# Attention plus expert layer on one core: TensorE's pair loop written out, expert rows scattered at six tiles a step

### Which function is being tuned?

```python
x = L0_attn_x
xn = _layernorm(x, axis=-1)
x = x + attn(xn, Wqkv, bqkv, Wproj, bproj) + ffn(xn, w_router, wi, wo)

# attn: att = where(causal, (rope(q) @ rope(k).T) / sqrt(8), -inf); softmax(att) @ v @ Wproj.T + bproj
# ffn:
dispatch, combine = _routing(xg, w_router)       # top 2 of 8 experts, capacity 64 per group
expert_in = einsum('gth,gtec->gech', xg, dispatch)
h = gelu(einsum('gech,ehf->gecf', expert_in, wi))
expert_out = einsum('gecf,efh->gech', h, wo)
out = einsum('gech,gtec->gth', expert_out, combine)
```

### Which lines change?

TensorE's attention is written out for all pairs, from -1 to 16, with constant wait values and addresses. The other engines keep their loops. `sent_until` now counts tiles: the scatters start with pair 3 as before, at six tiles (twelve calls) a pair, and the 64 tiles are out with pair 13; before it was four tiles a pair up to pair 10 and eight from pair 11 to 14.

```diff
 def sent_until(n):
-    return max(0, n - 2) if n < 11 else min(PAIRS, 2 * n - 12)
+    return min(TILES, 6 * (n - 2)) if n > 2 else 0
...
         @block.tensor
...
-            sweep(pe, attend, -1, 3, 13, 17)
+            for n in range(-1, PAIRS + 1):
+                attend(n, n % 2, n // 2)
...
         @block.gpsimd
...
             def attend(n, u, h):
                 add_bias(n, u, h)
-                for t in range(TP * sent_until(n - 1), TP * sent_until(n)):
+                for t in range(sent_until(n - 1), sent_until(n)):
                     for c in range(2):
                         nc.gpsimd.indirect_dma_start(
```

### Where does the old version spend its time?

One profiled execution on the slowest core, in us unless ns is written; L12 is line 12 of the kernel. 1 busy time (PEld: TensorE's weight loads), 2 busy tenths in 40 slices (PEclk: granted clock), 3 DMA queues, 4 the chain that ended last, 5 costly groups with the idle time before them and its releaser, 6 DMA issues.

```text
span 590.6 us, 25480 instructions
## 1 busy us (share of the span) xinstructions
PE 489.3 (83%) x10598; PEld 366.8 (62%) x10598; DVE 358.8 (61%) x730; ACT 313.7 (53%) x528; POOL 304.0 (51%) x293
## 2 busy tenths in 40 slices
PE   4799999679979899789798798888999884979880
PEld 2345455467758778577677677667877762546560
DVE  7988787788957767466576567756777610111110
ACT  3477777325656666466466556646666672432310
POOL 7688888600000782623515416154777764066776
PEclk9899999758999999799799899989999997899995
DMA  4267778612132132122321403213324123255643
GB/s 125 66 190 214 216 206 231 189 34 48 44 83 65 36 100 80 36 72 62 81 67 50 98 22 95 68 33 104 79 58 104 45 58 102 61 129 89 133 49 31
DMA packets 81942, 53.90 MB, mean 91 GB/s; under 512 B 12301, under 2 KB 78431, under 8 KB 80240
## 3 DMA queue, kind: packets, MB, share of 16 engines
q1 hardware_dynamic: 73136, 48.02, 31.0%
q0 software_dynamic: 8704, 4.32, 5.6%
HBM read 28.80 MB, written 29.95 MB: 99 GB/s over the span
## 4 chain that ended last, share of the span: by engine, by line
issue 38%; POOL 22%; PE 19%; DVE 8%; DMA 6%; ACT 4%; POOLq 1%; SPq 1%; ACTq 0%; DVEq 0%
POOL slot_rows L1086 16%; PE PS L464 4%; PE PS L636 4%; DMA stages<-slot_rows 3%; DVE mx L934 3%; ACT xd L661 3%; PE PS L448 3%; POOL shared L1034 2%; PE PS L518 2%; PE PS L498 2%; PE PS L459 2%; DVE qt L810 2%; POOL out L1102 1%; DMA out<-x_in,meta_i 1%; PE PS L510 1%
## 5 line engine op out<-in xcount | busy, mean ns | idle before, releaser
L934 DVE TENSOR_REDUCE mx<-PS 128x4 f32<-128x1024 f32 (+3 forms) x224 | 201.9, 917 | 103.8 <-PE PS L501 103.6
L1086 POOL DMA_INDIRECT slot_rows<-xd x128 | 124.9, 976 | 40.1 <-issue 40.1
L523 PE MATMUL PS<-qt,kt 128*64 128x64 f16 x2048 | 112.9, 198 | 18.5 <-issue 14.7
L1034 POOL TENSOR_TENSOR shared<-shared,b_all 128x512 f32<-128x512 f32 x16 | 20.4, 1273 | 178.2 <-DMA shared<-x 178.1
L498 PE MATMUL PS<-kt,qt 65*64 65x64 f16 (+2 forms) x1536 | 103.9, 233 | 8.3 <-DVE mx L934 8.3
L501 PE MATMUL PS<-kt,qt 128*64 128x64 f16 x2048 | 110.3, 201 | 0.5 <-issue 0.4
L527 PE MATMUL PS<-qt,kt 65*64 65x192 f16 (+2 forms) x1536 | 104.9, 226 | 4.0 <-issue 4.0
L523 PEld LDWEIGHTS PS<-qt,kt 128*64 128x64 f16 x2048 | 90.1, 113 | 24.7 <-issue 16.7
L713 ACT ACTIVATE shared<-PS 128x1024 f32<-128x1024 f32 x64 | 65.6, 1024 | 71.3 <-PE PS L523 69.5
L724 ACT ACTIVATE shared<-PS 128x1024 f32<-128x1024 f32 x64 | 65.6, 1024 | 60.0 <-PE PS L527 60.0
L498 PEld LDWEIGHTS PS<-kt,qt 65*64 65x64 f16 x1536 | 78.0, 116 | 23.5 <-DVE mx L934 12.5
(11 more groups left out here) (104 smaller groups left out, 632.1 us busy)
## 6 DMA issues: line engine op xcount, KB each, us to landing
qk_parts<-parts SPq DMA_DIRECT2D x32, 256.0 KB, 2.6
kt<-qk_parts SPq DMA_DIRECT2D x32, 192.0 KB
qt<-qk_parts SPq DMA_DIRECT2D x32, 192.0 KB
x_in<-x SPq DMA_DIRECT2D x16, 256.0 KB, 3.3
qk_parts<-parts SPq DMA_DIRECT2D x32, 128.0 KB, 2.5
shared<-x SPq DMA_DIRECT2D x16, 256.0 KB
out<-shared SPq DMA_DIRECT2D x16, 256.0 KB, 4.8
slot_rows<-slot_fill SPq DMA_DIRECT2D x16, 132.0 KB, 3.4
```

The source lines that it names most:

```text
L523: ins = nc.tensor.matmul(dst[KQ * s:KQ * s + KQ, 0:KQ], columns(kt[u][b_], P, s, pr, c, c + 1), columns(qt[u][b_], P, s, pr, c, c + 1), st ...
L934: nc.vector.reduce_max(mx[:, b_, pairs[0]:pairs[-1] + 1, chunk], view[:, :, 0:KQ * (chunk + 1)], AX).then_inc(mx_done, 1)
L1086: nc.gpsimd.indirect_dma_start(slot_dram, bass.IndirectOffsetOnAxis(ap=xd_i[:, t, ROW + c:ROW + c + 1], axis=0), xd[:, t, 0:ROW], None, bo ...
```

### How long did it take before?

| what | before |
|---|---|
| median of 3 runs | 600.42 us (594.03 to 601.1) |
| the profiled execution | 592.45 us |
| its span | 590.6 us |
| granted TensorE clock, mean | 0.931 |
| PE busy | 489.3 us (83%) |
| DVE busy | 358.8 us (61%) |
| ACT busy | 313.7 us (53%) |
| POOL busy | 304.0 us (51%) |
| chain that ended last | issue 38%, POOL 22%, PE 19%, DVE 8%, DMA 6%, ACT 4% |
| instruction DMA queue q8 | 89 packets, 1.46 MB |

### What was expected?

TensorE was taken to set the attention's pace. About 25 us from four loop jumps, 5 us from the scatters and perhaps 1 more, together 30 us, gave 600.4 - 30 = 570 us, 562 to 580 in eight cases of ten.

### Faster or slower?

Faster: a run takes 5.9% less time than it did.

| what | before | after |
|---|---|---|
| median | 600.76 us (594.03 to 603.31, 4 runs) | 562.23 us (560.45 to 565.94, 4 runs) |
| the profiled execution | 592.45 us | 561.6 us |
| its span | 590.6 us | 559.8 us |
| granted TensorE clock, mean | 0.931 | 0.948 |

After over before is 0.9405, with a 95% interval of 0.9326 to 0.9483: faster, as forecast, and inside the range of 562 to 580 us, near its lower end. Thirteen later runs of the kernel before, beside the experiments, had a median of 595.2 us (593.57 to 605.47).

What follows compares the result with a forecast made beforehand.

Steps and rivals of the forecast that it cites:

- The loop's term: TensorE's attention loop: a turn written out saves about 6.2 us; four jumps back make 25 us.
- The half clock: TensorE in the loop: clock 0.89 to 1.00, lower in every other stretch, following the pause of 3.3 to 3.6 us.
- The scatters' term: End of attention: earlier scatters remove both TensorE waits; L602 starts about 492, not 496.91, 5 us saved, perhaps 1 more.
- the last scatter go out two pairs earlier: GpSimd: at twelve calls a step (15.4 us, inside a 21 us pair) the last scatter goes out two steps earlier.
- The feared loss: ScalarE, VectorE and SyncE, still in loops, might show their own turns once TensorE no longer hides them; smaller gain.
- the base of the sum: Whole kernel: the time the 30 us were subtracted from, 600.4 us, giving 570 us.

### Why was the prediction right, and where its size was off?

The main cause: TensorE's loop over pairs jumped back four times, and each jump left TensorE standing for 3.3 to 3.6 us and then working at half clock, 6 to 6.5 us in all. With the loop kept and only the scatters moved, the span was 583.6 us; with TensorE written out as well it was 559.8 us. So 23.8 of the 30.8 us by which the span fell are the loop's. The other 7.0 us are the scatters', and they are a difference: the scatters gave more at the end, and an earlier stretch took longer. By stretches, in us (L602 are TensorE's transposes near the end of a pair's work, L549 its weighted sums):

| stretch of the profiled execution | before | scatters moved alone | changed kernel |
|---|---|---|---|
| start to L602 of pair 2 | 189.26 | 192.60 | 192.46 |
| from there to the last L549 of the attention | 300.65 | 300.14 | 276.04 |
| from there to the end | 100.69 | 90.86 | 91.30 |

**The loop's term was right.** It was reckoned at four jumps of 6.2 us, 25 us, from a turn of 48.2 us against two pairs of 21 us; the two kernels that differ in the loop alone differ by 23.8 us in span, and the stretch with the loop fell by 24.6 us. It was read as waiting for instructions behind the jump, with the low clock as a consequence. That the time goes into the jump is shown by the branches of the loops of the kernel before (in ns: least, median, most; PEldq, ACTq and DVEq are the instruction streams of TensorE, ScalarE and VectorE):

```profile
L94 PEldq COMPARE_BRANCH  x5: 83/3637/3877, 237.4 to 429.3; - x5
L94 ACTq COMPARE_BRANCH  x5: 40/45/50, 236.6 to 428.5; - x5
L94 DVEq COMPARE_BRANCH  x5: 50/56/62, 239.3 to 430.1; - x5
```

Each of TensorE's four branches that jump back took 3.63 to 3.88 us, and the last, which leaves the loop, 0.08 us. The register operations behind them took 0.06 to 0.07 us, and entering the loop, at 195.6 us, brought no wait for issue over 0.5 us. A kernel with one jump left, over four pairs, shows its cost alone: a branch of 3.63 us, 3.31 us of pause, and 6.5 us more from pair to pair, with the clock at 0.50 (the 1.2 GHz level) behind the pause, while the other pairs of that loop ran within 0.5 us of written-out ones. A kernel with four jumps over a few instructions lost nothing (559.39 us). So neither jumping as such nor the loop's registers is dear; it is TensorE's jump back over whole pairs.

That the branch waits for instructions to be fetched is argued, not shown. The instruction queue fits: 83 packets written out, 85 with one far jump, 89 with four, 83 with four short ones, and in each of the four long branches of the kernel before one packet of 0.02 MB moved. The fetch itself was not timed, and no length between a few instructions and two pairs was tried.

The Trainium skill, in the page "Runtime: NRT & Kernel Launch", section "Instruction fetch mechanics", says that fetching runs ahead in sequence only, and that a taken branch to code outside what is held must wait for that code to come by DMA. The trace agrees: far jumps cost a pause of 3.0 to 3.6 us and bring extra packets, short ones do neither.

**The half clock was right, and counted in the right place.** The forecast took it in by measuring whole turns and not the pause alone; four pauses by themselves would have given 14 us. The Trainium skill ("TensorE: Matmul & The Clock Gate", Part 1) says that the array falls to the lower clock when it stands idle and gets the full one back by working. The stretch behind the one jump over four pairs agrees: 0.50, then 0.80, then 1.00 within 6 us.

**The scatters' term was right in kind and too small.** It was given as 5 us for the wait at the end of the attention and perhaps 1 us behind it. From the last weighted sum (L549) to L602 it took 7.00 us before (489.91 to 496.91) and 2.00 us after (468.50 to 470.50): 5.0 us, as said. From L602 to the end it took 93.7 us before and 89.3 us after, 4.4 us less and not 1. About half of this lies in work at the lower clock, which fell in the pause: it was 0.50 from 496 to 504 us before, and 1.00 at the same place after. The first eight expert products (L518) took 5.82 us before, in the chain of that kernel,

```profile
501.65 5.82 PE PS L518 x8
```

and 3.67 us after. The clock can fall there without that pause, too: in the kernel with four short jumps it was 0.50 from 472 to 474 us, and these products took 5.37 us. The forecast also had the last scatter go out two pairs earlier; by the code it is one, pair 13 instead of 14, and that was enough: it went out 30 us before the last L549. Beside the faster TensorE the old pace would have cost more, 569.79 against 562.23 us, as sixteen calls and an add_bias take GpSimd about 21.6 us and a pair only 21.

**The feared loss did not come.** ScalarE, VectorE and SyncE kept their loops, and it was held possible that their own turns would show once TensorE no longer hid them. Pairs ran at 21 us all the same, TensorE's longest wait on ScalarE in the written-out pairs was 0.7 us, and the branches of ScalarE and VectorE above show that their jumps back over two pairs took 0.06 us at most. Why theirs are short was not tested; they have far fewer instructions in a turn.

**That the sum came so near is in part luck.** The terms, 25, 5 and perhaps 1 us, were put together as 30 us, and the profiled executions differ by 30.8 us in span. But the scatters' term was 3.4 us too small, and the stretch up to L602 of pair 2 took 3.2 us longer after the change, which no term had; the two nearly cancel.

**The step that missed is the base of the sum.** The 30 us came from the rows of an execution of 592.45 us and were taken from 600.4 us, the median of three runs that lay between 594.03 and 601.1 us. From its own execution the sum gives 592.45 - 30 = 562.5 us; measured were 562.23 us. That execution was faster than every timed run of the kernel before, and thirteen later ones had a median of 595.2 us. The extra 8 us of the forecast were not a mechanism.

### What carries over to other kernels?

Where an engine that sets the pace runs a hardware loop with a long body, look once per turn for a pause that ends on "issue" and at the time of the branch itself (TensorE's took 3.3 to 3.9 us here), and price the whole turn against the same work written out, since the pause also costs clock behind it; writing out the pacing engine alone was enough here, and the others, whose branches took 0.06 us or less, could keep their loops. When one engine is sped up, ask which other engine's schedule was hidden behind it: here the scatters had to be moved as well, or 7.6 us of the gain would have stayed out. Take a sum read from one execution from the time of that execution, not from a median of others.

### What did the hardware show that was not expected?

- A jump back over a few instructions is nearly free on TensorE: the branches took 0.08 to 0.36 us and the matmuls behind the first loop followed with a gap of 0.13 us, while a jump over two or four pairs stopped it for 3.0 to 3.6 us. The stop shows in the trace as the duration of the branch: 3.29 to 3.88 us where it jumped back, 0.08 us where it left the loop.
- The pause was as long for a turn of four pairs (3.31 us) as for one of two (2.97 to 3.56 us).
- The same code found the clock differently from one execution to another: from 175 to 180 us, in pair 2, which all kernels run alike, TensorE's clock was 0.67 in the profiled execution of before and 0.50 in those of the changed kernel and of all four kernels of the experiments. By L602 of that pair the changed kernel was 3.2 us behind (192.46 against 189.26 us), perhaps in part for this. Part of the spread between runs may come from there; that was not tested.
